# Keys of a graph kernel made a chunk earlier, and four of 25 count banks on a PSUM bank of their own

## The diff under test

`OWN` names the banks 4, 11, 17 and 22 of each chunk. TensorE writes them to PSUM bank 5 in place of the ring, and VectorE copies them to SBUF (`copy_bank`); ScalarE copies the other 21, and the ring of three turns over those 21. The keys of chunk c + 2 are made in chunk c, between the marks of batch 4 and the copy of bank 22; TensorE transposes the keys of chunk c + 1 at bank 5 in place of 20, and ScalarE copies them when all its banks of chunk c are copied. VectorE's chunk now begins with the add of the product before; the first edge group and marks 0 to 2 of the next chunk come last. The three first keys' gathers and two of the key rows are made within the lead rounds. The gather of the wide list is one instruction in place of two. The four copies of `dst_cols` are written in the other loop order. The chunk loop runs from 1 to CHUNKS - 1, with the last chunk written out.

```diff
 RING = 3
+OWN = (4, 11, 17, 22)
+SHARED = BANKS - len(OWN)
 SHIFT = 7
...
-KEYS_AT = 20
+KEYS_AT = 5
+AHEAD = 3
 BURSTS = (2, 8, 14, 20)
...
     LEAD0 = 2
+    KEYS_ROUND = LEAD - 3
     EVEN = GROUPS // 32 * 32
...
         turn_ps, sps = banks[6], banks[7]
+        own_ps = banks[5]
         KEY0, LO0 = 0, P
...
+        def turn_of(k):
+            return k - sum(o < k for o in OWN)
+
+        def bank_counts(k):
+            nodes = BANK * PAIR
+            return counts[:, :, k * nodes:(k + 1) * nodes].rearrange("p q (i m) -> p q i m", m=PAIR)
+
+        def in_order(bank):
+            return bank[:, 0:BANK * KEYS].rearrange("p (i q m) -> p q i m", q=NT, m=PAIR)
+
         def column(a):
...
             for s, places in ((halves_free, HALVES), (sums_copied, 3), (sums_turned, 3), (edges_added, 2),
-                              (banks_done, CREDIT), (chunk_summed, 1), (chunk_added, 1)):
+                              (banks_done, CREDIT), (chunk_summed, 1), (chunk_added, 1), (own_free, 1)):
                 pool.sem_inc(s, places)
...
-            with pool.Fori(0, CHUNKS + 1) as c:
+            with pool.Fori(0, CHUNKS + 2) as c:
                 pool.wait_ge(listed_stored, 64)
...
                 pool.sem_inc(gathers_begun, 1)
-                for k in range(2):
-                    pool.indirect_dma_start(begins[0:PAIRS, k * P:(k + 1) * P], None, listed_rows,
-                                            bass.IndirectOffsetOnAxis(tile_slot[0:PAIRS, k:k + 1], 0)
-                                            ).then_inc(begins_loaded, 16)
+                pool.indirect_dma_start(begins[0:PAIRS, :], None, listed_rows,
+                                        bass.IndirectOffsetOnAxis(tile_slot[0:PAIRS, 0:1], 0)
+                                        ).then_inc(begins_loaded, 16)
                 pool.wait_ge(row_staged, c + 1)
...
                 copy_sums(g, g % GPC)
-            with act.Fori(LEAD0, LEAD - 2) as r:
+            with act.Fori(LEAD0, KEYS_ROUND) as r:
                 round_copies(r)
...
                                ).then_inc(keys_ready, 1)
-            for r in range(LEAD - 2, LEAD):
+            for r in range(KEYS_ROUND, LEAD):
                 round_copies(r)
...
                 for k in range(BANKS):
-                    act.wait_ge(banks_done, c * BANKS + (k + 1 + CREDIT))
-                    nodes = BANK * PAIR
-                    nc.scalar.copy(counts[:, :, k * nodes:(k + 1) * nodes].rearrange("p q (i m) -> p q i m", m=PAIR),
-                                   cps[k % RING][:, 0:nodes * NT].rearrange("p (i q m) -> p q i m", q=NT, m=PAIR)
-                                   ).then_inc(banks_free, 1)
+                    if k not in OWN:
+                        act.wait_ge(banks_done, c * BANKS + (k + 1 + CREDIT))
+                        nc.scalar.copy(bank_counts(k), in_order(cps[turn_of(k) % RING])).then_inc(banks_free, 1)
                     if k in SUMS_AT:
...
                         copy_sums(c * GPC + (LEAD * GPC + j), j)
-                    if k == KEYS_AT:
-                        copy_keys(c + 1)
+                copy_keys(c + 1)
...
                 round_groups(r, r == 0)
-            with pe.Fori(LEAD0, LEAD - 2) as r:
+            with pe.Fori(LEAD0, KEYS_ROUND) as r:
                 round_groups(r)
...
                         pe.wait_ge(marks_ready, c * BATCHES + (b + 1))
-                    if k >= RING:
-                        pe.wait_ge(banks_free, c * BANKS + (k + 1 - RING))
+                    turn = turn_of(k)
+                    to = own_ps if k in OWN else cps[turn % RING]
+                    if k in OWN:
+                        pe.wait_ge(own_free, c * len(OWN) + (OWN.index(k) + 1))
+                    elif turn >= RING:
+                        pe.wait_ge(banks_free, c * SHARED + (turn + 1 - RING))
                     for i in range(BANK):
                         n = (k % BPB) * BANK + i
-                        last = nc.tensor.matmul(cps[k % RING][:, i * KEYS:(i + 1) * KEYS],
+                        last = nc.tensor.matmul(to[:, i * KEYS:(i + 1) * KEYS],
                                                 mark_lo[b % MARKED][:, n // INTER, :, n % INTER],
...
-                pe.wait_ge(banks_free, (c + 1) * BANKS)
+                pe.wait_ge(banks_free, (c + 1) * SHARED)
+                pe.wait_ge(own_free, (c + 1) * len(OWN) + 1)
                 pe.wait_ge(chunk_added, c + 1)
...
                 dve.wait_ge(turned, q + 1)
-                dve.tensor_copy(dst_cols[:, :, q * PER:(q + 1) * PER].rearrange("p g t -> p t g"),
-                                banks[q][:, 0:PER * GROUPS].rearrange("p (t g) -> p t g", g=GROUPS)).then_inc(setup, 1)
+                dve.tensor_copy(dst_cols[:, :, q * PER:(q + 1) * PER],
+                                banks[q][:, 0:PER * GROUPS].rearrange("p (t g) -> p g t", g=GROUPS)).then_inc(setup, 1)
             steps[0] += TURNS
...
             link(dve.tensor_copy(tile_f[0:PAIRS, 0:CHUNKS], turn_ps[0:PAIRS, 0:CHUNKS]), setup, steps)
-            for k in range(2):
-                link(dve.tensor_scalar(tile_rows[:, :, k], tile_f[:, :], float(SPAN // STRIDE),
-                                       float(k * P // STRIDE), ALU.mult, ALU.add), setup, steps)
-            dve.wait_ge(agg_zeroed, 1)
-            round_groups(1)
-            dve.wait_ge(x_high, 1)
-            split_x(0)
+            link(dve.tensor_scalar(tile_rows[:, :], tile_f[:, :], float(SPAN // STRIDE), None, ALU.mult), setup, steps)
...
             def stage_tile(c):
-                dve.tensor_copy(tile_slot[0:PAIRS, :], tile_rows[0:PAIRS, bass.ds(c, 1), :].rearrange(
-                    "p a k -> p (a k)")).then_inc(tile_staged, 1)
+                dve.tensor_copy(tile_slot[0:PAIRS, :], tile_rows[0:PAIRS, bass.ds(c, 1)]).then_inc(tile_staged, 1)
...
-                dve.wait_ge(begins_loaded, c * 32 + 32)
+                dve.wait_ge(begins_loaded, c * 16 + 16)
                 n = c * STEPS
...
-            def make_keys(c):
+            def make_keys(c, before=True):
                 dve.wait_ge(near_loaded, c * 16 + 16)
+                if before:
+                    dve.wait_ge(keys_turned, c)
                 n = c * STEPS + 2
...
+            def copy_bank(c, i):
+                dve.wait_ge(banks_done, c * BANKS + (OWN[i] + 1 + CREDIT))
+                dve.tensor_copy(bank_counts(OWN[i]), in_order(own_ps)).then_inc(own_free, 1)
+
             stage_tile(0)
-            with dve.Fori(2, LEAD - 3) as r:
-                round_groups(r)
-                split_x(r - 1)
+            dve.wait_ge(agg_zeroed, 1)
+            round_groups(1)
             stage_row(0)
-            round_groups(LEAD - 3)
-            split_x(LEAD - 4)
-            split_x(LEAD - 3)
-            make_keys(0)
-            round_groups(LEAD - 2)
-            split_x(LEAD - 2)
+            dve.wait_ge(x_high, 1)
+            split_x(0)
+            split_x(1)
+            round_groups(2)
+            make_keys(0, False)
+            stage_tile(1)
+            split_x(2)
+            split_x(3)
+            round_groups(3)
+            stage_row(1)
+            split_x(4)
+            split_x(5)
+            round_groups(4)
+            split_x(6)
+            round_groups(5)
+            make_keys(1)
+            stage_tile(2)
             dve.wait_ge(x_split, NT // PIECE)
             dve.wait_ge(pads_ready, 2)
-            round_groups(LEAD - 1, batches=2)
-
-            def head(c, chunks):
+            round_groups(6, batches=2)
+            stage_row(2)
+            round_groups(7)
+            mark_batch(0, 2)
+
+            def first_group(c, chunks=None):
                 g = c * GPC + LEAD * GPC
-                stage_tile(c + 1)
-                if chunks is not None:
-                    mark_batch(c, 0)
+                base = base_of(g - GPC)
                 mark(g, 0, 0)
-                base = base_of(g - GPC)
-                if chunks is not None:
-                    mark_batch(c, 1)
-                add(g - GPC, 0, base, chunks)
                 mark(g, 1, 0)
                 put(g, 0)
-                mark_batch(c, 2)
-
-            def rest(c, before, groups):
-                g = c * GPC + LEAD * GPC
-                base = base_of(g + (1 - GPC))
+                add(g - GPC, 0, base, chunks)
+
+            def second_group(c, before, groups):
+                g = c * GPC + (LEAD * GPC + 1)
+                base = base_of(g - GPC)
                 if before is not None:
                     add_chunk(before, groups)
-                stage_row(c + 1)
+                mark(g, 0, 1)
+                mark(g, 1, 1)
+                put(g, 1)
+                add(g - GPC, 1, base, c + 1)
+
+            def chunk(c, before, groups, last=False):
+                second_group(c, before, groups)
+                copy_bank(c, 0)
                 mark_batch(c, 3)
-                mark(g + 1, 0, 1)
-                add(g + (1 - GPC), 1, base, c + 1)
```

(48 more changed lines are left out.)

## What the kernel has to compute

```python
# x: 6250 x 128, edge_attr: 206250 x 128, dst is sorted
def _L0_gnn_ref(x, edge_index, edge_attr, W1, b1, W2, b2, ln_w, ln_b, gn_w, gn_b, gn_ms):
    src, dst = (edge_index[0], edge_index[1])
    msg = x[src] + edge_attr
    agg = jax.ops.segment_sum(msg, dst, num_segments=N)
    h = jax.nn.relu(agg @ W1 + b1) @ W2 + b2
    # h: normalised over all, then over nodes, then gelu(h) + x
x = _layernorm(x + _L0_gnn_ref(...), axis=-1)
```

## The kernel as it stood

| what | value |
|---|---|
| median of 3 runs | 907.92 us (906.58 to 910.07) |
| the profiled execution | 911.31 us, span 909.3 us |
| TensorE matmul busy | 729.4 us (80%) |
| TensorE weight load busy | 633.5 us (70%) |
| VectorE busy | 678.4 us (75%) |
| ScalarE busy | 383.4 us (42%) |
| GpSimd busy | 145.4 us (16%) |
| mean granted TensorE clock | 0.959 of full speed |

### One profiled run, no edit

One profiled execution on the slowest core, in us unless ns is written; L12 is line 12 of the kernel. 1 busy time (PEld: TensorE's weight loads), 2 busy tenths in 40 slices (PEclk: granted clock), 3 DMA queues, 4 the chain that ended last, 5 costly groups with the idle time before them and its releaser, 6 DMA issues.

```text
span 909.3 us, 25887 instructions
## 1 busy us (share of the span) xinstructions
PE 729.4 (80%) x9449; PEld 633.5 (70%) x9449; DVE 678.4 (75%) x1185; ACT 383.4 (42%) x841; POOL 145.4 (16%) x91
## 2 busy tenths in 40 slices
PE   3486569888988888988889988889988889989950
PEld 2464448777877777877777877777877777877830
DVE  5844777877878877878877878877878877844576
ACT  0200034355433555433554433554434554424464
POOL 1210022120221220221120221220221220200000
PEclk9987989899999999999999999999999999999975
DMA  6669973443334443334444334443334444303004
GB/s 173 228 216 361 360 262 99 124 147 115 104 100 121 147 144 116 106 97 125 147 144 114 107 94 128 147 144 112 109 93 130 147 144 113 94 25 141 0 1 141
DMA packets 89477, 123.25 MB, mean 136 GB/s; under 512 B 9029, under 2 KB 85018, under 8 KB 89260
## 3 DMA queue, kind: packets, MB, share of 16 engines
q1 hardware_dynamic: 78992, 112.83, 39.9%
q0 software_dynamic: 6240, 5.08, 2.1%
q10 hardware_dynamic: 4228, 5.12, 1.8%
HBM read 118.91 MB, written 4.03 MB: 135 GB/s over the span
## 4 chain that ended last, share of the span: by engine, by line
PE 48%; DVE 26%; issue 11%; DMA 7%; ACT 5%; DVEq 2%; ACTq 1%; POOL 0%; SPq 0%; POOLq 0%
PE bank L693 33%; DVE pool_m L982 12%; DMA edges<-in_edge_attr_dram 5%; PE bank L622 3%; PE bank L672 3%; ACT counts L519 3%; DVE onehot L875 3%; PE bank L740 3%; PE bank L750 2%; PE bank L656 1%; PE bank L636 1%; DMA agg<-in_dst_dram 1%; DMA begins<-listed,tile_slot 1%; DVE node_f L965 1%; DVE node_f L957 1%
## 5 line engine op out<-in xcount | busy, mean ns | idle before, releaser
L519 ACT CAST counts<-bank 128x490 fp32r<-128x490 f32 x625 | 318.3, 606 | 324.0 <-PE bank L672 324.0
L693 PE MATMUL bank<-counts,x_hi 128*128 128x250 f32 x1225 | 293.5, 284 | 29.6 <-ACT counts L519 29.6
L693 PE MATMUL bank<-counts,x_lo 128*128 128x250 f32 x1225 | 290.6, 281 | 0.0
L982 DVE TENSOR_TENSOR pool_m<-listing,turned_lo 128x3328 bf16<-128x3328 bf16 x125 | 236.7, 1893 | 30.1 <-PE bank L672 26.7
L693 PEld LDWEIGHTS bank<-counts,x_hi 128*128 128x128 f32 x1225 | 234.8, 192 | 33.4 <-ACT counts L519 33.4
L672 PE MATMUL bank<-pool_m 128*128 128x98 bf16 x3125 | 211.2, 210 | 33.0 <-ACT counts L519 22.7
L693 PEld LDWEIGHTS bank<-counts,x_lo 128*128 128x128 f32 x1225 | 235.2, 192 | 0.0
L672 PEld LDWEIGHTS bank<-pool_m 128*128 128x128 bf16 x3125 | 161.9, 99 | 77.6 <-ACT counts L519 75.2
L982 DVE TENSOR_TENSOR pool_m<-listing,turned_key 128x2548 bf16<-128x2548 bf16 x125 | 184.5, 1476 | 0.0
L622 PE MATMUL bank<-edges,onehot 128*32 128x128 f32 x3228 | 126.7, 293 | 30.1 <-DMA edges<-in_edge_attr_dram 23.3
L429 POOL DMA_INDIRECT begins<-listed,tile_slot x52 | 101.9, 1959 | 297.1 <-DVE tile_slot L935 265.2
(11 more groups left out here) (149 smaller groups left out, 407.9 us busy)
## 6 DMA issues: line engine op xcount, KB each, us to landing
edges<-in_edge_attr_dram SPq DMA_DIRECT2D x134, 768.0 KB, 4.5
out_dram<-pool_m SPq DMA_DIRECT2D x6, 512.0 KB
begins<-listed,tile_slot POOLq DMA_INDIRECT x52, 4.2
agg<-in_dst_dram SPq DMA_DIRECT2D x1, 768.0 KB
agg<-in_src_dram ACTq DMA_DIRECT2D x1, 768.0 KB
listed<-agg ACTq DMA_DIRECT2D x1, 768.0 KB
begins<-listed,row_slot POOLq DMA_INDIRECT x26, 4.3
w<-in_L_gnn_W_dram ACTq DMA_DIRECT2D x2, 128.0 KB, 2.2
```

Of the source, the lines that this page charges most:

```text
L519: nc.scalar.copy(counts[:, :, k * nodes:(k + 1) * nodes].rearrange("p q (i m) -> p q i m", m=PAIR), cps[k % RING][:, 0:nodes * NT].rearran ...
L693: last = nc.tensor.matmul(sps[:, 0:CHUNK], part[:, q, :], counts[:, q, :], start=(q == 0 and part is x_hi), stop=(q == NT - 1 and part is ...
L982: last = dve.tensor_tensor(to[b % MARKED], values[:, :, 0:n, :].to_broadcast([P, BLOCKS_B, n, INTER]), of.to_broadcast([P, BLOCKS_B, n, IN ...
```

## Timing with the edit

Change in run time: -2.4%.

The changed kernel takes 886.83 us, median of 4 runs (883.79 to 889.25), beside 908.97 us for the kernel before (906.58 to 910.07). The ratio is 0.9758, 95% interval 0.9721 to 0.9796. The forecast was 863 us, between 850 and 880.

A forecast was written before the change was run, and what follows sets the result against it. VectorE was taken as the new bound: 1.4 us less in each of 25 chunks, 35 us, and 10 us net at the start, so 908 - 35 - 10 gives 863 us, expected between 850 and 880.

The forecast's parts named there:

- VectorE as the new bound: In the chunk loop, after the change VectorE bounds the chunk, which falls from 27.33 us to 25.8 to 26.1.
- The price of the own copies: In VectorE's chunk, four added copies of 490 elements, estimated at 0.6 us each, 2.4 in all.
- VectorE's chunk as 25.5 us of work and "some 0.3 of waits": VectorE's work per chunk, 23.1 + 2.4 = 25.5 us, plus some 0.3 of waits with TensorE: 25.8 to 26.1 us.
- The other route of the prediction: Path from product end to the last own copy, about 14 us, plus the 11.7 us product: the same chunk time.
- 606 ns for the longest of ScalarE's copies: In the count, ScalarE's 25 copies, 606 ns each at most, take no more than the count.
- each product at 11.7 us: On TensorE, the product closing each chunk takes 11.70 us, and this was used for the chunk after the change.
- The start: Ahead of the loop: no 6.75 us gather wait, column copies perhaps 4 us less, against five serial gathers; 10 us net.
- The fear of the slower side: Serial gathers stall the lead by 20 us or more and own-bank copies make chunks 27.6 us: about 930 us; slower, chance 0.03.

## Looking back

### Why the prediction was wrong: VectorE's loop left 1.6 us bare in a chunk

**The main cause of the measured time.** The kernel became faster since VectorE goes on during the product, where it had waited 2.94 us in each chunk, and since its keys, made a chunk ahead, no longer hold TensorE's count. This is read from the timelines; no run moved the keys alone. VectorE then bounds the chunk: 26.52 us, where it was 27.32. With the rest of the change kept but all 25 banks copied by ScalarE, the kernel took 869.3 us (ratio 0.9553); with the change whole, 886.8 us (0.9758). So the rest of the change is the gain, and the four copies by VectorE cost some 17 us of it. Most of that is the chunk, 25.90 us without them, which makes 14.3 us over 23 chunks. Some 6 us more are chunks disturbed by a lower clock, nearly absent without the copies; about 3 us come back at the start and the end. With the own banks alone, in the old order, the kernel took 990.9 us.

**VectorE as the new bound: right.** The prediction said that VectorE would bound the chunk after the change. Taking VectorE's copies away shortened the chunk by 0.6 of their 2.3 us, and then the count by TensorE and ScalarE, with the product, was the bound. Putting the copy of bank 22 ahead of the keys, so that VectorE waited 1.37 us for TensorE in a chunk, made the chunks 28.4 and 29.6 us and the kernel 941.1 us long.

**The price of the own copies: right.** Estimated at 0.6 us each from shorter rows; in the trace one is 0.66 us long and the next instruction starts 0.58 us after it, 2.3 us a chunk. The Trainium skill, "VectorE: DVE Perf Modes", section "Why PSUM operands drop a tier", says that an fp32 operand in PSUM holds VectorE to its single rate. By the 0.96 GHz of that page's clock table, 490 elements are an estimated 0.51 us, and the 0.58 us of the trace agree with that rate and a small fixed part.

**The step that failed: VectorE's chunk as 25.5 us of work and "some 0.3 of waits", 25.8 to 26.1 us in all.** The work was sized rightly, the bare time was not. The 25.5 us came from 27.33 less the waits of 2.94, 0.89 and 0.35 us, plus the four copies, and so held 0.56 us that were no work. They stand in VectorE's timeline before, between the last instruction of one turn of its loop and the first of the next:

```profile
471.42 0.08 DVE L967 DVE_READ_ACCUMULATOR junk<-junk  x1
472.07 0.17 DVE L935 COPY tile_slot<-tile_rows 125x2 int32 x1 [0.56 <-DVE junk L967]
```

In the changed kernel no turn stands between these two, and the second starts 0.14 us after the end of the first:

```profile
482.96 0.08 DVE L979 DVE_READ_ACCUMULATOR junk<-junk  x1
483.18 0.15 DVE L946 COPY tile_slot<-tile_rows 125x1 int32 x1
```

The work forecast is then 24.9 us, and 26.52 less the idle 1.60 us is 24.92. For bare time and waits the sum had 0.56 + 0.3 = 0.86 us; the trace has 1.60, which is 1.30 ahead of the add and 0.30 ahead of a one-hot, with no engine to wait for. The term put at nothing is what the loads of the bases of the edge groups cost together with the loop. Before, one of them stood in the 2.94 us wait for the product, where it cost nothing; after the change it stands right behind the turn, and nothing covers either. With the two loads moved behind a one-hot, the 1.30 us became 0.57, the size of the 0.56 of before. Written out, VectorE's loop gave a chunk of 25.57 us and a time of 857.95 us, nothing else being changed. Over 23 chunks of the loop 0.95 us are 22 us. That the 0.56 us of before are the turn follows from their place and size; no run wrote out the loop of the kernel before.

The other route of the prediction was right: 14 us from the end of a product to the last own copy, plus 11.7. With the loop written out, the next product begins 13.9 us after the end of the one before, held by ScalarE's last copy; in the changed kernel it is 14.9 us, since this path runs through VectorE. So it was the sum for VectorE that came out 0.4 to 0.7 us short. The prediction also took 606 ns for the longest of ScalarE's copies, where it is their mean (575 to 657 ns); nothing in its sum hangs on that.

The Trainium skill, "Advanced Engine Details and Errata", section "Control Flow Timing", gives a branch about 51 ns and a compare-and-branch about 108 ns. No run here times the branch alone; with the loads moved away, 0.57 us ahead of the add still had no other engine as a cause, so the branch by those figures would be a small part of it.

**A step that was missing: the clock.** The prediction took each product at 11.7 us. After the change five of the 25 lasted 13.1 to 13.7 us at a granted clock of 0.84 to 0.88, and the chunks with such a product, or behind one, took 27.1 us. Over 23 chunks the excess above 26.52 us each is 616.4 - 610.0 = 6.4 us; before, above 27.32, it was 4.0 us, nearly all in two chunks. The net loss is 2.4 us. Moving the two register loads alone took 12.6 us off the kernel, of which some 7 are the shorter chunk (0.3 us times 23) and the rest the clock.

**The start: right in direction, too large.** Forecast 10 us, measured 6.0. The wait of 6.75 us for chunk 0's gather is gone and the four column copies fell from 7.63 to 2.05 us, more than the forecast 4 us. Yet the first count began at 121.03 us instead of 119.51, and the first product at 136.01 instead of 142.55. In both kernels the chain that ended last goes in the lead rounds mostly through the loads of edge data, 6 to 9 us each one behind the other; that these hold the start is argued from there.

**The sum.** 35 us were forecast from the chunks and 16.0 measured; 10 at the start and 6.0 measured. Of the 19 us missing in the chunks, 13.8 are the chunk itself, 0.8 us shorter in place of 1.4, 2.8 are two chunks too many (25 in place of the 23 between the first and the 24th add), and 2.4 are the clock. The fear of the slower side, gathers in series that stall the lead by 20 us, did not come: VectorE waited 1.84 and 1.86 us for them in the lead.

### What to carry to other kernels

Once an engine's waits are filled with work, what lay hidden in them comes to light: ask of each idle time that a change removes whether the turn of the loop or the load of a register stood in it, and add them to the new bound. An idle time that the profile puts down to the engine's own last instruction may be the turn of its loop and is no work. When a change makes an engine the bound, test each part of it alone: work moved to that engine for its own reasons (here the four copies) costs time until the next bound takes over (here 0.6 of 2.3 us a chunk). Once the bare time is gone the same part may pay. The chunk was 25.57 us with the own banks and the loop written out, and 25.90 without own banks, where VectorE was not in the chain; from these two the own banks are worth an estimated 0.3 us a chunk there, which was not tried. An estimate by two routes, the engine's sum and the path through the others, should be taken at the larger, with the bubbles in both.

### What the runs showed of the hardware

- Writing out VectorE's loop of 23 chunks took 0.95 us from a chunk of 26.52 us and 29 us from the kernel, 22 us of it by the chunk and the rest nearly all by products that no longer ran in part at the lower clock.
- A register load behind one one-hot of 0.59 us was not hidden in a loop: 0.25 us stood bare behind it, in place of 0.73 us ahead of the add.
- The four column copies of 408 elements from PSUM to bf16 fell from 2.0 to 2.3 us each to 0.57 us by the order of the loops alone, when the innermost dimension of the write lost its stride and that of the read took it.
- TensorE's clock fell in some of these kernels and not in others that differ little. With waits of 1.69 and 1.42 us ahead of a count and of the product, part of five of 25 products ran at the lower level. With the register loads moved, at 1.50 and 1.41 us, only the third product did, and the granted clock was 1.00 from 200 to 700 us; with the loop written out, at 1.38 and 1.27 us, it was 1.00 there too. With the own banks alone, where TensorE waits 1.19, 1.35 and 1.54 us within one count, it was 0.90 from 300 to 400. The wait ahead of the product is the same in the first two, so it does not explain the fall. No run set the waits by themselves, and the cause stays open. The Trainium skill, "TensorE: Matmul & The Clock Gate", Part 1, says that the default state is throttled and that activity releases the throttle. The kernel that waits most also has the lowest clock here, which agrees in direction.
